# Unit 0 of a two-layer interaction network replicated by TensorE with 0/1 matrices in place of DRAM, with layer 0 of units 1 to 5 placed later and gathers three units ahead at first

### Which function is being tuned?

```
e  = stack([tbl_f[ids[:, f]] for f in range(39)], axis=1)            # 1024 x 39 x 16
z0 = einsum("bid,bjd->bdij", e, e).reshape(B, 16, 39*39)
cur0 = relu(einsum("bdk,kl->bld", z0, W0))                           # 1024 x 128 x 16
next_h, direct0 = split(cur0, 2, axis=1)                             # 64 and 64
z1 = einsum("bid,bjd->bdij", e, next_h).reshape(B, 16, 39*64)
cur1 = relu(einsum("bdk,kl->bld", z1, W1))
z  = concatenate([direct0, cur1], axis=1).sum(-1)                    # 1024 x 192
h  = relu(concatenate([z, dense_ctx], axis=1) @ W_top1 + b_top1)     # 208 -> 512
h  = relu(h @ W_top2 + b_top2)                                       # 512 -> 256
y  = h @ W_top3
```

### Which lines change?

- The selection matrices `sel_pair` and `sel_hid` (0 and 1) are loaded at the start. Unit 0's 39 stored rows are loaded once (`x_first`, not replicated), and six matmuls replicate them to the rows of `own`, `hop` and the four `near` tiles in PSUM. Unit 0's wraps are not stored.
- Unit 0's rectified hidden half is replicated by four matmuls straight into the two `factor` tiles; it isn't stored to DRAM or loaded.
- VectorE's layer-0 products of unit 1 go inside unit 0 (near after step 0, far after step 1), those of unit 2 behind unit 0's last steps, and those of units 3, 4 and 5 one or more steps later than before inside units 1, 2 and 3. TensorE's and ScalarE's lists move with them.
- GpSimd gathers three units ahead of its first subtraction and not four; SyncE's list is reordered for the first units; 6 warm-up matmuls in place of 8, behind the gather and not the store.
- `cur1` becomes the fourth bank of one PSUM tensor `wide`, whose first three are `zs`.

The core of the diff (left out: declarations, the unchanged per-unit lists that became functions, and pure renamings; `times` is the broadcast multiplication of before):

```diff
-FIRST_UNITS, POOL_GATHERS = 4, (2, 3, 3, 4)
+FIRST_UNITS, POOL_GATHERS = 3, (2, 3, 3, 4)
+LATE_NEAR = {1: 1, 2: 0, 3: 0}
...
 
-FACTORS = [("own", 0, 0), ("hop", 0, 0), ("own", 1, 0), ("hop", 1, 0)]
-for _u in range(UNITS):
-    _own, _hop = ([("own", _u + 2, 0)], [("hop", _u + 2, 0)]) if _u + 2 < UNITS else ([], [])
+FACTORS = [("own", 0, 0), ("hop", 0, 0), ("hid", 0, 0), ("own", 1, 0), ("hid", 0, 1), ("hop", 1, 0),
+           ("hid", 0, 2), ("hid", 0, 3), ("own", 2, 0), ("hop", 2, 0)]
+for _u in range(1, UNITS):
     _hid = [("hid", _u, t) for t in range(TJ)]
-    FACTORS += _hid[:2] + _own + _hop + _hid[2:] if _u == 0 else _own + _hid[:1] + _hop + _hid[1:]
+    if _u + 2 < UNITS:
+        _n = LATE_NEAR.get(_u, -1) + 1
+        FACTORS += _hid[:_n] + [("own", _u + 2, 0)] + _hid[_n:_n + 1] + [("hop", _u + 2, 0)] + _hid[_n + 1:]
+    else:
+        FACTORS += _hid
 FACTOR_AT = {f: k for k, f in enumerate(FACTORS)}
-
-
...
         h2 = sb("h2", [P, M2, RS])
 
+        pair_pick = hid_rep[0][0:FIELDS, :, :].rearrange("p t u -> p (t u)")[:, 0:(NEAR + 2) * PAIR0].rearrange("p (n l) -> p n l", l=PAIR0)
+        hid_pick = hid_rep[0][HALF:P, 2, :].rearrange("p (t l) -> p t l", l=P)
+        x_first = hid_rep[0][0:FIELDS, 3, :]
+        own_first = hid_rep[1][0:PAIR0, 0, :]
+        hop_first = hid_rep[1][0:PAIR0, 1, :]
         w0_back = z0[:, :, 0:WIDE]
         w1_whole = feat_rep[1][:].rearrange("p s u -> p (s u)")[:, 0:NSPLIT * WIDE].rearrange("p (n l) -> p n l", l=WIDE)
 
         cur0 = ps("cur0", [P, U])
-        cur1 = ps("cur1", [P, U])
         factor = [ps(f"factor{k}", [P, U]) for k in range(2)]
-        zs = ps("zs", [P, DMAX, U])
+        wide = ps("wide", [P, DMAX + 1, U])
+        zs = wide[:, 0:DMAX, :]
...
         def stored(u):
-            return 16 * (1 + len(WRAPS)) * (u // EB + 1)
+            return 16 * (1 + len(WRAPS)) * (u // EB + 1) - (16 * len(WRAPS) if u % EB == 0 else 0)
+
+        def h_at(u):
+            return 16 * ((u + 1) // 2)
+
+        def near_made(u):
+            return 2 * u + 2
+
+        def far_made(u):
+            return 2 * u + 3
 
...
@@ -212,18 +241,22 @@
                 sp.wait_ge(gathered[q], 16 * FG * (u // EB + 1))
                 sp.dma_start(bass.AP(x_dram.tensor, u * X_UNIT, [[DIM, P], [FB * U, FG], [1, DIM]]),
...
+                for row, g0, g1, p0, p1 in WRAPS if u else []:
                     sp.dma_start(bass.AP(x_dram.tensor, u * X_UNIT + row * U, [[DIM, p1 - p0], [FB * U, g1 - g0], [1, DIM]]),
                                  emb[q][p0:p1, g0:g1, :]).then_inc(x_stored[q], 16)
 
+            def load_first():
+                sp.wait_ge(x_stored[0], stored(0))
+                sp.dma_start(x_first, bass.AP(x_dram.tensor, 0, [[U, FIELDS], [1, U]])).then_inc(x_first_in, 16)
+
...
             def load_pair(u):
                 sp.wait_ge(x_stored[u % EB], stored(u))
-                if u:
-                    sp.wait_ge(factor_moved, FACTOR_AT["hop", u - 1, 0] + 1)
+                if u > 1:
+                    sp.wait_ge(factor_moved, MOVED_AT["hop", u - 1, 0] + 1)
                 sp.dma_start(own[:], bass.AP(x_dram.tensor, u * X_UNIT, [
                     [U, FIELDS], [0, CYC], [1, U]])).then_inc(own_in, 16)
-                if u:
-                    sp.wait_ge(z0_made, 2 * u)
+                if u > 1:
+                    sp.wait_ge(z0_made, far_made(u - 1))
                 sp.dma_start(near[:], bass.AP(x_dram.tensor, u * X_UNIT, [
...
             def load_hidden(u):
-                if u >= 2:
-                    sp.wait_ge(factor_moved, FACTOR_AT["hid", u - 2, TJ - 1] + 1)
-                sp.wait_ge(h_stored[u % 2], 16 * (u // 2 + 1))
+                if u == 1:
+                    sp.wait_ge(z0_made, far_made(0))
+                elif u == 2:
+                    sp.wait_ge(pair_spread, NEAR + 2)
+                    sp.wait_ge(hid_spread, TJ)
+                elif u > 2:
+                    sp.wait_ge(factor_moved, MOVED_AT["hid", u - 2, TJ - 1] + 1)
...
                 sp.dma_start(hid_rep[u % 2][:], bass.AP(h_dram.tensor, u * H_UNIT, [
                     [TJ * U, GJ], [0, GI], [1, TJ * U]])).then_inc(hid_in[u % 2], 16)
 
@@ -260,27 +298,27 @@
                 sp.dma_start(top0[HALF:DIRECT_DENSE, :], dense_t).then_inc(mlp_in, 16)
 
             store_x(0)
-            load_pair(0)
+            load_first()
+            load_feat(0)
             store_x(1)
-            sp.wait_ge(near_in, 16)
-            sp.wait_ge(hop_in, 16)
-            load_feat(0)
             load_pair(1)
             store_x(2)
+            load_feat(1)
             load_pair(2)
             load_hidden(1)
-            load_feat(1)
             for u in range(UNITS):
-                if u + 3 < UNITS:
+                if u > max(LATE_NEAR) and u + 3 < UNITS:
                     store_x(u + 3)
                 if 0 < u < UNITS - 1:
                     load_feat(u + 1)
                     load_hidden(u + 1)
+                if u <= max(LATE_NEAR):
+                    store_x(u + 3)
                 if u + 3 < UNITS:
                     load_pair(u + 3)
                 if u + 2 < UNITS:
                     store_hidden(u + 2)
...
+            def unit_first():
+                act.wait_ge(pair_spread, 1)
+                nc.scalar.activation(own_first, factor[0][0:PAIR0, :], ACT.Copy).then_inc(first_moved, 1)
+                act.wait_ge(pair_spread, 2)
+                nc.scalar.activation(hop_first, factor[1][0:PAIR0, :], ACT.Copy).then_inc(first_moved, 1)
+                relu0(0)
+                move("own", 1, 0)
+                round_hi(0, 0)
+                round_phi(0, 0)
+                move("hop", 1, 0)
+                round_hi(0, 1)
+                round_phi(0, 1)
+                round_hi(0, 2)
+                relu0(1)
+                store_hidden(1)
+                round_phi(0, 2)
+                move("own", 2, 0)
+                round_hi(0, 3)
+                move("hop", 2, 0)
+                relu0(2)
+                move("hid", 1, 0)
+
+            def unit_late(u):
+                if LATE_NEAR[u] == 1:
+                    move("hid", u, 1)
+                    round_hi(u, 0)
+                    relu1(u - 1)
+                    round_phi(u, 0)
+                    move("own", u + 2, 0)
+                    round_hi(u, 1)
+                    move("hid", u, 2)
+                    round_phi(u, 1)
+                    move("hop", u + 2, 0)
+                    round_hi(u, 2)
+                    move("hid", u, 3)
+                    round_phi(u, 2)
+                    round_hi(u, 3)
+                else:
+                    round_hi(u, 0)
+                    relu1(u - 1)
+                    move("own", u + 2, 0)
+                    round_phi(u, 0)
+                    move("hid", u, 1)
+                    move("hop", u + 2, 0)
+                    round_hi(u, 1)
+                    move("hid", u, 2)
+                    round_phi(u, 1)
+                    move("hid", u, 3)
+                    round_hi(u, 2)
+                    round_phi(u, 2)
+                    round_hi(u, 3)
+                relu0(u + 2)
+                if u + 1 not in LATE_NEAR:
+                    move("own", u + 3, 0)
+                move("hid", u + 1, 0)
+
+            def unit(u):
+                round_hi(u, 0)
+                relu1(u - 1)
+                if u < UNITS - 2:
+                    move("hop", u + 2, 0)
+                round_phi(u, 0)
+                move("hid", u, 1)
+                round_hi(u, 1)
+                move("hid", u, 2)
+                round_phi(u, 1)
+                move("hid", u, 3)
+                if u < UNITS - 2:
+                    relu0(u + 2)
+                tower_step(u)
                 round_hi(u, 2)
                 round_phi(u, 2)
                 round_hi(u, 3)
-                if u == 0:
-                    relu0(2)
                 if u + 3 < UNITS:
                     move("own", u + 3, 0)
                 if u + 1 < UNITS:
                     move("hid", u + 1, 0)
+
+            unit_first()
+            for u in range(1, UNITS):
+                if u in LATE_NEAR:
+                    unit_late(u)
+                else:
+                    unit(u)
             relu1(UNITS - 1)
             mlp1(ROUNDS - 1)
             mlp2(ROUNDS - 1)
@@ -423,35 +509,44 @@
             dve.wait_ge(w1_rounded, 1)
...
+            def make_z0_first():
+                dve.wait_ge(w0_folded, 1)
+                dve.wait_ge(first_moved, 1)
+                dve.wait_ge(pair_spread, 4)
+                times(z0[:, 0:2, :], wide[0:PAIR0, 0:2, :], own_first, 2).then_inc(z0_made, 1)
+                dve.wait_ge(pair_spread, 6)
+                times(z0[:, 2:NEAR, :], wide[0:PAIR0, 2:NEAR, :], own_first, NEAR - 2).then_inc(z0_made, 1)
+                dve.wait_ge(first_moved, 2)
+                times(z0[:, NEAR:, :], wide[0:PAIR0, 0:FAR, :], hop_first, FAR).then_inc(z0_made, 1)
+
```

(188 more changed lines are left out.)

28 lines of the change are left out of this document (14 added, 14 removed).

### Where does the old version spend its time?

One profiled execution on the slowest core, in us unless ns is written; L12 is line 12 of the kernel. 1 busy time (PEld: TensorE's weight loads), 2 busy tenths in 40 slices (PEclk: granted clock), 3 DMA queues, 4 the chain that ended last, 5 costly groups with the idle time before them and its releaser, 6 DMA issues.

```text
span 786.0 us, 7726 instructions
## 1 busy us (share of the span) xinstructions
PE 728.5 (93%) x2480; PEld 448.3 (57%) x2480; DVE 692.1 (88%) x515; ACT 379.3 (48%) x538; POOL 499.7 (64%) x420
## 2 busy tenths in 40 slices
PE   0747699899999999999999999999999999999996
PEld 0314365456666666656666666656666666666654
DVE  1228598999999999999999999999999999999893
ACT  1004345455455555455445555455445555455452
POOL 6765388678667766777667766677667776423230
PEclk9968799999999999999999999999999999999999
DMA  4577789888878777888778877987777877875500
GB/s 122 133 173 195 157 201 209 183 200 194 203 177 194 185 187 177 210 206 190 173 166 192 195 185 172 211 210 187 175 169 193 190 186 174 205 200 128 121 0 0
DMA packets 101836, 136.18 MB, mean 173 GB/s; under 512 B 73148, under 2 KB 79727, under 8 KB 89861
## 3 DMA queue, kind: packets, MB, share of 16 engines
q1 hardware_dynamic: 91252, 131.75, 69.1%
q0 software_dynamic: 10240, 2.64, 3.5%
q10 hardware_dynamic: 304, 1.31, 0.6%
HBM read 127.46 MB, written 8.20 MB: 173 GB/s over the span
## 4 chain that ended last, share of the span: by engine, by line
PE 80%; DMA 8%; DVE 3%; POOL 3%; issue 2%; SPq 2%; ACT 1%; DVEq 0%; POOLq 0%
PE cur L530 18%; PE cur L510 13%; PE cur L537 12%; PE cur L538 12%; PE cur L513 10%; PE cur L544 7%; DMA near<-x_dram 5%; PE cur L520 4%; POOL emb L176 3%; PE mlp_ps L558 2%; PE mlp_ps L566 2%; DMA x_dram<-emb 2%; DVE zr L453 1%; SPq L216 1%; DMA h_dram<-act 1%
## 5 line engine op out<-in xcount | busy, mean ns | idle before, releaser
L176 POOL DMA_INDIRECT emb<-table,ids_sb x320 | 305.8, 956 | 88.2 <-issue 76.5
L185 POOL TENSOR_TENSOR z_plo<-zr,z_hi 128x1024 fp32r<-128x1024 f32 (+1 forms) x96 | 193.7, 2018 | 181.1 <-ACT z_hi L319 151.1
L314 ACT ACTIVATE z_hi<-zs 128x1024 fp32r<-128x1024 f32 (+1 forms) x128 | 145.2, 1135 | 286.5 <-DVE zs L448 286.5
L537 PE MATMUL cur<-z_hi,w_hi 128*128 128x512 f32 x448 | 230.0, 513 | 0.0
L453 DVE TENSOR_TENSOR zr<-feat_rep,factor 128x1536 f32<-128x1536 f32 (+1 forms) x128 | 206.2, 1611 | 0.0
L530 PE MATMUL cur<-zr,w_sb 128*128 128x512 f32 x384 | 187.8, 598 | 7.6 <-DVE zr L453 7.5
L461 DVE TENSOR_TENSOR z_lo<-zs,z_hi 128x1024 fp32r<-128x1024 f32 (+1 forms) x128 | 172.4, 1347 | 9.8 <-PE cur L544 8.6
L448 DVE TENSOR_TENSOR zs<-feat_rep,factor 128x1024 f32<-128x1024 f32 (+1 forms) x128 | 173.4, 1354 | 8.3 <-ACT factor L339 4.7
L538 PE MATMUL cur<-z_hi,w_lo 128*128 128x512 f32 x448 | 178.1, 398 | 0.0
L510 PE MATMUL cur<-z,w_sb 117*128 117x512 f32 x256 | 121.8, 620 | 19.2 <-DVE z L434 19.2
L537 PEld LDWEIGHTS cur<-z_hi,w_hi 128*128 128x128 f32 x448 | 85.0, 190 | 45.9 <-issue 26.2
(11 more groups left out here) (30 smaller groups left out, 321.7 us busy)
## 6 DMA issues: line engine op xcount, KB each, us to landing
feat_rep<-x_dram SPq DMA_DIRECT2D x32, 1280.0 KB, 8.7
hid_rep<-h_dram SPq DMA_DIRECT2D x31, 1024.0 KB, 13.0
near<-x_dram SPq DMA_DIRECT2D x32, 936.0 KB
own<-x_dram SPq DMA_DIRECT2D x32, 234.0 KB
hop<-x_dram SPq DMA_DIRECT2D x32, 234.0 KB
emb<-table,ids_sb POOLq DMA_INDIRECT x320
h_dram<-act SPq DMA_DIRECT2D x30, 128.0 KB, 4.0
x_dram<-emb SPq DMA_DIRECT2D x32, 80.0 KB
```

Of the source, the lines that this page charges most:

```text
L176: nc.gpsimd.indirect_dma_start(emb[q][:, g, :], None, table, bass.IndirectOffsetOnAxis(ids_sb[:, k:k + 1], 0)).then_inc(gathered[q], 16)
L185: nc.gpsimd.tensor_tensor(z_plo[k % PLO_BUFS][:, 0:POOL_LO[t], :], zr[n % ZR_BUFS][:, 0:POOL_LO[t], :], z_hi[n % HI_BUFS][:, DVE_LO[t]:SPL ...
L314: nc.scalar.activation(z_hi[n % HI_BUFS][:, 0:DVE_LO[t], :], zs[:, 0:DVE_LO[t], :], ACT.Copy).then_inc(hi_made, 1)
L537: nc.tensor.matmul(cur1[:], w1_hi[:, S_AT[t] + s, :], z_hi[n % HI_BUFS][:, s, :], start=False, stop=False)
```

### What were the times without the change?

| what | value |
|---|---|
| time, median of 3 | 786.66 us (785.48 to 787.22) |
| time of the profiled execution | 787.82 us |
| span of the profiled execution | 786.0 us |
| TensorE busy | 728.5 us (93%), 2480 matmul records |
| VectorE busy | 692.1 us (88%) |
| GpSimd busy | 499.7 us (64%) |
| ScalarE busy | 379.3 us (48%) |
| mean granted TensorE clock | 0.978 |
| DRAM traffic over the span | 173 GB/s mean, 136.18 MB in DMA packets |

### Did it help?

New time over old: 1.0331, so slower.

The changed kernel took 815.61 us (median of 4 runs, 805.84 to 818.72) against 786.07 us for the kernel before (785.41 to 787.22): a ratio of 1.0331 with a 95% interval of 1.0288 to 1.0374. By the medians the change costs 29.5 us.

What follows compares the result with a forecast made beforehand. It took TensorE and VectorE as busy and unchanged from 200 to 400 us, so only the opening could move: 20.5 us earlier, less 6 of waits, plus 0.7 on near tiles, made 15.2 us, so 771.5 us, range 765 to 780.

Steps and rivals of the forecast that it cites:

- The even stretch doesn't change.: From 200 to 400 us: no instruction changes, TensorE busy all the time, VectorE 194.19 us of 200, DMA share 0.80.
- Unit 0's products start 20.5 us earlier, at about 40.5 us.: Opening: unit 0's first layer-1 products skip the trip through DRAM, starting at about 40.5 us, not 61.17.
- the time of the first layer-0 result: Opening, unit 0: the layer-0 result comes at 38.5 to 39.5 us, hardly sooner than the 39.10 before.
- Unit 1's hidden rows cost some 4 us of waiting, the last replicating products some 2 us.: Opening: given back, some 4 us for unit 1's replicated hidden rows through DRAM and 2 us for the last replicating products.
- About 11 us of waits for near tiles, as before.: VectorE, with units 3 and 4 gathered later: 11 us of near-tile waits, about as many as the 11.7 before.
- The rival: Units 3 to 5: later gathers hold near tiles, SyncE's queue the hidden loads; 7 us more each, 792 us; slower 0.06.
- DMA needed faster than before.: Loads after the later gathers of units 3 and 4 need DMA faster; share already 0.84 from 120 to 140 us.

### Why was the prediction wrong?

I forecast 771.5 us (765 to 780) and a faster kernel; it took 815.61 us against 786.07 us. The main cause is that the change lets GpSimd gather three units ahead and not four before its first subtraction. After that it has 12 gathers a unit for a need of 10, so that the lead grows by 2 of 10 a unit, and the near tiles (the replicated rows that VectorE multiplies for layer 0) of units 4 to 7, 9 and 10 come late: VectorE stood 32.2 us for near tiles. With four units ahead put back and nothing else, the changed kernel took 784.61 us, so that the whole loss of 29.5 us is gone. With three ahead but 16 gathers a unit in place of 12 it took 786.82 us. And with three ahead in the kernel before, otherwise untouched, that kernel took 863.76 us.

Point by point:

- *The even stretch doesn't change.* Right. From the reduction of unit 7 to that of unit 31 the two kernels take 515.19 and 515.00 us.
- *Unit 0's products start 20.5 us earlier, at about 40.5 us.* The mechanism was right and the size too large: 45.18 us, 16.0 us earlier. The term that was off is the time of the first layer-0 result, put at 38.5 to 39.5 and measured at 43.31. Over half of it is the clock: the 8 matmul records of layer 0's near part took 6.18 us in place of 3.60, at a granted clock of 0.58 in the stretch from 34.5 to 40.5 us. The rest is in small parts: the warm-up began 3.2 us earlier and not 4, its twelve records took 8.2 us where three quarters of the old 9.68 are 7.3, and the six replicating products took 6.2 us where six of 0.9 are 5.4.
- *Unit 1's hidden rows cost some 4 us of waiting, the last replicating products some 2 us.* Both happened and both were larger: VectorE stood 6.49 us ahead of unit 1's products and 6.17 us for the fourth replicating product of unit 0's hidden half, which TensorE has behind the whole of unit 1's layer 0 in its list: 12.7 us where 6 were reckoned.
- *About 11 us of waits for near tiles, as before.* This is the step that failed. It took the waits of the kernel before (7.90 and 3.78 us) over to a kernel whose gathers come up to a unit later, without counting them. Measured were 32.2 us in seven waits. The count could have been made before the run: 30 gathers at first and 12 a unit put unit 7's last one in unit 4, for a product at the head of unit 5, and the timeline of the kernel before gives a gather every 1.25 us and 10.3 us from the issue of unit 0's store (19.61) to its near product (29.93). In the changed kernel it is 12.0 us for unit 5 (133.92 to 145.88) and 21.2 us for unit 7 (184.38 to 205.56).
- *The rival: late gathers hold the near tiles of units 3 to 5, and SyncE's in-order list the loads behind them, 792 us.* This was the right mechanism, given a chance of 6 in 100 (all that I gave to a slower kernel) and too low a price: 21 us, as a delay of 7 us paid once in each of three units, for a kernel that ended 44.1 us above the forecast. It is a ring: GpSimd's gathers stand behind subtractions, which wait for the products, which wait for the near tile, which waits for the gathers. A late gather delays the next one, and GpSimd stood idle for 9.67 us ahead of the gather that everything waited for. So the lag grew with every unit (2.38, 5.41, 7.71, 12.27 us) until the surplus of 2 gathers a unit had caught up. In the last step, from 7.71 to 12.27 us, SyncE's order has a part too: of the four tiles, that of unit 7 alone was loaded behind two loads of 1280 and 1024 KB issued just ahead of it.
- *What the near tiles don't explain.* The forecast was missed by 44.1 us, and putting four units ahead back returns 31.0. The kernel with four ahead is still 13.1 us above the forecast. In it unit 0's products start 5.2 us later than forecast (45.71), the waits for the fourth replicating product and for unit 1's hidden rows come to 12.8 us in place of 6, and 3.27 us ahead of unit 2's products were not forecast at all, while near tiles cost 2.7 us (or 6.6, with a wait whose release the trace doesn't show) and not 11. That makes 7 to 11 of the 13.1 us; the rest was not traced.
- *DMA needed faster than before.* Wrong in sign: its share fell to 0.46 from 120 to 140 us, where it was 0.84. The transfers weren't issued yet.

In the ring TensorE's lower clock goes with the loss and is not what made it: what VectorE waits for there is near tiles, 32.2 us. Where TensorE stood for the ring it was granted less (0.83 from 120 to 140 us, 1.00 before), and its busy time rose by 22.1 us, to 750.6, for 16 more records; with the gathers four ahead it was 738.3 us. Where the traces show the clock costing time by itself is the opening, some 2.6 us in the near part of unit 0's layer 0. (The Trainium skill, "TensorE: Matmul & The Clock Gate", Part 1, has an idle array at 1.2 GHz and a busy one at 2.4 GHz; the trace agrees: in the changed kernel the records with `z_hi` start 0.43 us apart (52.48 and 52.91) in the stretch from 50 to 53.3 us, where the granted clock is 0.52, and 0.23 us apart from 53.3 us on, where it is 1.00.)

Why the rest of the change, without the gathers, brings only what it does (784.61 against 786.20 us for the kernel before on the same chip, not to be told apart) is shown in part. Of the 15.5 us by which unit 0's products start earlier in that kernel, 10.7 are left when unit 1's start (and the kernel before has unit 3's near product of 2.2 us behind it by then), 4.4 at the reduction of unit 1's layer-1 result and 2.9 at that of unit 7. VectorE's waits in between are 6.31 us for the fourth replicating product, 6.49 us ahead of unit 1's products and 3.27 us ahead of unit 2's. The late place of layer 0 in units 2 and 3, with the order of SyncE's list that goes with it, costs some 4.6 us there (780.00 us without it, on another chip). Whether moving the fourth replicating product ahead of unit 1's layer 0 would return its 6 us was not tried.

### What carries over to other kernels?

- When a producer's work is interleaved with work that depends on its own output, the lead at the start is not slack that can be shortened to start the dependent work sooner: count, unit by unit, at which item of the list each transfer is issued and at which item it is needed. Here a surplus of 2 in 12 needed several units to win back one unit of lead, and each late unit slowed the refill.
- An idle engine and a DMA share that falls (0.84 to 0.46) while the time gets longer pointed here to a ring of waits and not to a resource; the chain in order of time shows it as the same sequence of lines coming back, with a period of 24.8 and 25.7 us where a unit of the even stretch takes 21.5 to 22.8.
- One part of a change can hide what another costs: the late order of layer 0 looked worth 33.4 us with three units ahead, and cost some 4.6 us with four. Such an order has to be judged again once its reason is gone.

### What did the runs show of the hardware?

TensorE was granted a clock of 0.58 from 34.5 to 40.5 us in the changed kernel, though it was counted busy without a gap since 20.16 us, so that it ran at 1.2 GHz for most of that stretch. What it did before were twelve matmul records that contract 39 rows onto 117, in place of the warm-up's 117 rows by 128; from 28 to 34.5 us the clock was 0.86 already. Windows of the changed kernel:

```profile
24.00:28.00 4.00, 4.00 (x8) 1.48 (x7) 0.00 (x0) 0.00 (x0) 3.07 (x4) 1.00 1.05 247
28.00:34.50 6.50, 6.50 (x13) 2.17 (x12) 1.22 (x1) 1.19 (x2) 4.97 (x6) 0.86 0.45 72
34.50:40.50 6.00, 6.00 (x9) 2.56 (x9) 2.89 (x2) 0.00 (x0) 4.48 (x6) 0.58 0.52 133
```

It is no accident of one run: in the other four kernels with these records the clock over the same two stretches was 0.93 and 0.51 (four units ahead), 0.82 and 0.63 (late place in unit 1 only), 0.60 and 0.87 (16 gathers a unit), 0.63 and 0.83 (late place in unit 1 only, four ahead). In the kernel before, where the same layer-0 products came straight behind the warm-up, it was 1.00 in both. But the kernel before with three units ahead has no such record either, and there the clock fell to 0.72 behind a pause of 1.92 us; its first near products took 5.40 us in place of 3.60:

```profile
34.21 5.40 PE L510 MATMUL cur<-z,w_sb 117*128 117x512 f32 x8 [1.92 <-DVE z L434]
...
34.50:40.50 6.00, 6.00 (x11) 2.50 (x11) 1.32 (x1) 0.00 (x0) 4.47 (x6) 0.72 0.85 178
```

So a fall like it came without any such record too, behind a pause, where the changed kernel shows none. Whether there it is the small contraction, or short gaps between these records that the profile counts as busy, no run separates.
